# Attention steps: long exponentials written over their scores in PSUM, and the long rest ahead of the short minimum on VectorE

### What is the reference?

```python
scores = (jnp.einsum('bshd,bthd->bhst', q_nope, k_nope) + jnp.einsum('bshd,btd->bhst', q_pe, k_pe)) * scale
scores = jnp.where(causal[None, None], scores, jnp.finfo(scores.dtype).min)
probs = jax.nn.softmax(scores, axis=-1)
out = jnp.einsum('bhst,bthd->bshd', probs, v).reshape(b, s, NH * V_DIM)
```

### Which lines change?

The long exponential is written in place, over its scores in PSUM; its high part and its rest are computed from there, and the two SBUF buffers for it go. TensorE therefore waits for the rest (`lo_ready`) before it writes new long scores into that buffer, in place of the exponential; ScalarE's wait for the rest ahead of a long exponential is dropped. On VectorE the long rest of the step before, and the low part of the weights behind it, move from the end of the step to between the long and the short minimum.

```diff
-        prob = [sb("prob_short", [P, 2, 512], F32), sb("prob_long", [P, 2, S], F32)]
+        prob_short = sb("prob_short", [P, 2, 512], F32)
...
-                    mm = nc.tensor.transpose(flip[:, at], prob[SHORT][:, s % 2, at], ident[:])
+                    mm = nc.tensor.transpose(flip[:, at], prob_short[:, s % 2, at], ident[:])
...
                     if s >= 2:
-                        pe.wait_ge(exp_ready[LONG], s - 1)
+                        pe.wait_ge(lo_ready, s - 1)
                     scores(s, LONG)
...
                 act.wait_ge(shift_ready[kind], s + 1)
-                if s >= 2:
-                    act.wait_ge(lo_ready if kind == LONG else flip_mm, s - 1)
-                nc.scalar.activation(prob[kind][:, s % 2, 0:width(s, kind)], score_of(s, kind), ACT.Exp,
+                if kind == SHORT and s >= 2:
+                    act.wait_ge(flip_mm, s - 1)
+                to = score_of(s, LONG) if kind == LONG else prob_short[:, s % 2, 0:width(s, SHORT)]
+                nc.scalar.activation(to, score_of(s, kind), ACT.Exp,
                                      bias=shift[:, s % (2 * WIN), kind:kind + 1], scale=-1.0).then_inc(exp_ready[kind], 1)
...
-                nc.scalar.activation(prob_hl[:, s % NHL, 0:n], prob[LONG][:, s % 2, 0:n], ACT.Copy).then_inc(hi_ready, 1)
+                nc.scalar.activation(prob_hl[:, s % NHL, 0:n], score_of(s, LONG), ACT.Copy).then_inc(hi_ready, 1)
...
-                nc.vector.tensor_tensor(prob_hl[:, s % NHL, n:2 * n], prob[LONG][:, s % 2, 0:n], prob_hl[:, s % NHL, 0:n],
+                nc.vector.tensor_tensor(prob_hl[:, s % NHL, n:2 * n], score_of(s, LONG), prob_hl[:, s % NHL, 0:n],
                                         ALU.subtract).then_inc(lo_ready, 1)
...
                 if s < STEPS:
                     least(s, LONG)
+                if 1 <= s <= STEPS:
+                    low_long(s - 1)
+                if s < STEPS and s > 0 and high_weights_at(s - 1) and new_pair(w) is not None:
+                    weights_low(new_pair(w))
+                if s < STEPS:
                     least(s, SHORT)
                 t = s - LAG
                 if t >= 0 and t % 2 == 1:
                     outputs(t)
                 if 1 <= s <= STEPS:
                     low_short(s - 1)
-                    low_long(s - 1)
-                if s < STEPS and s > 0 and high_weights_at(s - 1) and new_pair(w) is not None:
-                    weights_low(new_pair(w))
```

### What does the profiler show before the change?

How to read it: one execution, slowest core, us unless ns; L and a number is a source line. 1 busy time by engine, 2 the same in 40 slices (tenths; PEclk the granted TensorE clock), 3 DMA queues, 4 the chain that set the end, 5 groups by cost and what they waited for, 6 DMA issues and landing times. The chain is left out here.

```text
span 1361.9 us, 32734 instructions
## 1 busy us (share of the span) xinstructions
PE 1251.4 (92%) x12968; PEld 816.2 (60%) x12968; DVE 1056.2 (78%) x1643; ACT 966.2 (71%) x1650; POOL 830.9 (61%) x823
## 2 busy tenths in 40 slices
PE   4999997999999999999989999999999997499997
PEld 2555544666767666676766667676676665144443
DVE  5765525999999999999999999999999997532221
ACT  5655626888888888888878888888888886711110
POOL 0124406888878787888778877888888870112122
PEclk9999998999999999999999999999999999699999
DMA  7121115898998999999799999999899899899995
GB/s 276 35 98 63 32 62 134 141 191 166 174 179 151 187 165 183 171 164 177 154 172 179 170 173 167 176 159 193 166 159 165 160 170 156 190 230 250 233 227 128
DMA packets 568375, 222.09 MB, mean 163 GB/s; under 512 B 508896, under 2 KB 548320, under 8 KB 567328
## 3 DMA queue, kind: packets, MB, share of 16 engines
q1 hardware_dynamic: 557392, 194.57, 75.0%
q0 software_dynamic: 10832, 25.45, 7.4%
HBM read 52.17 MB, written 25.17 MB: 57 GB/s over the span
## 5 line engine op out<-in xcount | busy, mean ns | idle before, releaser
L1051 DVE TENSOR_TENSOR prob_hl_sb<-prob_long_sb,prob_hl_sb 128x1024 f16<-128x1024 f32 (+3 forms) x256 | 356.1, 1391 | 0.0
L1045 DVE TENSOR_REDUCE shift_sb<-score_long 128x1 f32<-128x1024 f32 (+3 forms) x256 | 260.0, 1015 | 37.6 <-PE score_long L873 37.3
L944 ACT ACTIVATE prob_long_sb<-score_long,shift_sb 128x1024 f32<-128x1024 f32 (+3 forms) x256 | 245.0, 957 | 54.0 <-DVE shift_sb L1045 53.3
L952 ACT ACTIVATE prob_hl_sb<-prob_long_sb 128x1024 f16<-128x1024 f32 (+3 forms) x256 | 230.6, 901 | 0.2
L1033 POOL TENSOR_TENSOR qf_res<-qf_res,cosT_res 64x512 f32<-64x512 f32 x124 | 189.8, 1531 | 8.5
L1037 POOL TENSOR_TENSOR qf_res<-qf_res,rot_res 64x512 f32<-64x512 f32 x124 | 185.8, 1499 | 9.5
L870 PE MATMUL score_long<-key_hi_res,qh_res 128*128 128x512 f16 (+3 forms) x512 | 176.3, 344 | 4.5 <-PEq L47 3.3
L902 PE MATMUL acc<-ch_res,prob_t_sb 128*128 128x65 f16 x1664 | 177.6, 194 | 1.7 <-DMA prob_t_sb<-prob_hl_sb 1.7
L904 PE MATMUL acc<-ch_res,prob_t_sb 128*128 128x65 f16 x1664 | 177.9, 193 | 0.0
L903 PE MATMUL acc<-cl_res,prob_t_sb 128*128 128x64 f16 x1664 | 177.7, 191 | 0.0
L1019 POOL TENSOR_TENSOR ql_res<-qf_res,qh_res 128x512 f16<-128x512 f32 x124 | 142.4, 1169 | 53.4 <-ACT qh_res L964 53.1
(11 more groups left out here) (228 smaller groups left out, 3201.7 us busy)
## 6 DMA issues: line engine op xcount, KB each, us to landing
rot_res<-qf_res POOLq DMA_DIRECT2D x256, 64.0 KB, 3.2
kept_o<-o_sb SPq DMA_DIRECT2D x32, 512.0 KB, 4.6
o_nat_sb<-kept_o SPq DMA_DIRECT2D x32, 512.0 KB, 6.9
wo_sb<-wo SPq DMA_DIRECT2D x16, 512.0 KB, 4.8
x_sb<-x SPq DMA_DIRECT2D x4, 1024.0 KB, 6.9
y_sb<-x SPq DMA_DIRECT2D x16, 256.0 KB, 3.3
kept_y<-y_sb SPq DMA_DIRECT2D x16, 256.0 KB, 2.0
prob_t_sb<-prob_hl_sb SPq DMA_TRANSPOSE x256, 4.3
```

Source lines behind the costliest of these rows:

```text
L944: nc.scalar.activation(prob[kind][:, s % 2, 0:width(s, kind)], score_of(s, kind), ACT.Exp, bias=shift[:, s % (2 * WIN), kind:kind + 1], sc ...
L952: nc.scalar.activation(prob_hl[:, s % NHL, 0:n], prob[LONG][:, s % 2, 0:n], ACT.Copy).then_inc(hi_ready, 1)
L1045: nc.vector.tensor_reduce(shift[:, s % (2 * WIN), kind:kind + 1], score_of(s, kind), AX.X, ALU.min).then_inc(shift_ready[kind], 1)
L1051: nc.vector.tensor_tensor(prob_hl[:, s % NHL, n:2 * n], prob[LONG][:, s % 2, 0:n], prob_hl[:, s % NHL, 0:n], ALU.subtract).then_inc(lo_rea ...
```

### How long did it take before?

| | us |
|---|---|
| median of three runs | 1362.12 |
| profiled execution, its own time | 1363.9 |
| its span in the trace | 1361.9 |
| busy, whole span: PE / DVE / ACT / POOL | 1251.4 / 1056.2 / 966.2 / 830.9 |
| busy in 200 us of attention (600 to 800): PE / DVE / ACT / POOL | 189.9 / 186.4 / 171.2 / 163.1 |
| TensorE's weight load before short scores waits for ACT's short exponential, 300 to 1140 | 58.3 (93 waits, longest 2.0) |
| ACT waits for DVE's minimum before a long exponential, 300 to 1140 | 48.7 (82 waits, longest 1.9) |
| ACT waits for TensorE's transposes of the short tile, 300 to 1140 | 64.9 (128 waits, longest 1.4) |
| 256-wide short exponential on ACT, mean | 0.467 |
| 64x512 f32 addition on POOL (L1037), shortest / median / longest | 1.259 / 1.286 / 2.175 |

### Faster or slower?

The kernel now needs 2.2% more time.

The changed kernel takes 1390.99 us (median of four runs, 1389.97 to 1395.65), the kernel before beside it 1360.69 us: 1.0225 times as long, 95% interval 1.0186 to 1.0264. In the traces the whole difference lies in attention: the 256 long rests start over 935.2 us before (215.1 to 1150.3) and over 965.5 us after (214.4 to 1179.9), 30.3 us more, where the spans differ by 28.0. Outside these stretches the traces of the eight kernels of this document have 420.7 to 429.3 us, in no order that a change explains, so some microseconds of a difference between whole times can come from there.

What follows compares the result with a forecast made beforehand. TensorE was taken to set most of each step, about 3.64 us. Per four steps, plus 0.75 minus 0.3 to 0.4 gave about plus 0.4 us; 64 times, plus 26 us: 1388 us, range 1358 to 1412.

Steps and rivals of the forecast that it cites:

- the 896 step: Step with the 896-wide long tile, no projection on TensorE: to grow by 0.7 to 0.8 us, once in four.
- Two holds: Short minimum behind the long rest, 3.4 us before next short scores; next long scores await that rest, ending at 3.5 us.
- the wait for the rest: Next long scores, started at 721.93 before, wait until about 723.0 for their buffer; their 1.0 us ends at 3.5 us.
- the old waits for the short exponential: TensorE waits some 2 us per eight-step window, short scores having one PSUM buffer; 0.3 to 0.4 us saved in four steps.
- disturbed: VectorE's 896-wide long rest takes 1923 ns against 1315 for 1024; at the undisturbed slope about 1.08 and 1.21 us.
- The other three steps: In every four steps, those without the 896-wide long tile: they hide VectorE's new order behind the projection, or nearly.

### Why was the prediction right?

The forecast was 1388 us (1358 to 1412), slower; 1390.99 us was measured. The kernel became slower because one step in four, that with the 896-wide long tile and no projection on TensorE (the 896 step below), grew from 2.76 to 3.52 us, counted from the start of its short scores to that of the next. Two holds meet in it. The next long scores overwrite the 1024-wide exponentials and must wait until VectorE has taken their rest, that is their low f16 part; and the short minimum, which the short exponential and the single buffer of short scores depend on, now stands behind that same rest. The two holds and the size of the loss were forecast; where the gain arises, and why the other steps do not grow, the forecast had only in part.

- **What the step costs.** The forecast summed a minimum of 1.09, a rest of 1.21, a minimum of 0.41 and an exponential of 0.47 us with hand-overs to 3.4 us, put the wait for the rest at about the same, 3.5 us, and so took 0.75 us in four steps. The step grew by 0.72 us on average (2.80 to 3.52). With both holds lifted, by the 1024-wide exponentials in SBUF and the short work first in that one step, the step was back at 2.75 us and the kernel took 1341.14 us: 1390.99 - 1341.14 = 49.9 us, or 0.78 us in four steps.
- **That both holds count.** With only the 1024-wide exponentials moved to SBUF the kernel took 1386.38 us, 4.6 us less, and TensorE waited 68.4 us for short exponentials where it had waited 62.0 us for rests (over the same 840 us). With only the short work put first in the 896 step it took 1427.13 us, since the rest then came 0.5 us later. Neither part undone alone brings the time back. The forecast had the two nearly equal; the wait for the rest is the one that ends later, by about 0.2 us (3.52 us for the step against 3.32 with that wait gone, 699.99 to 703.31 in the sample). That should give some 13 us in 64 steps; attention did become 10 us shorter in the traces, and the rest of the span 5 us longer, which leaves the 4.6.
- **What is gained.** The forecast credited 0.3 to 0.4 us in four steps, out of the old waits for the short exponential, for rests that are no longer stretched. The kernel with both holds lifted is 22.3 us faster than the one before (1341.14 against 1363.43 beside it), 0.35 us in four steps, so the size was right. The place is one that the forecast did not name: the last step of a window, 3.92 us on average before and 3.37 after. In 12 windows it was 4.63 us, because a stretched rest and the stretched low part of the weights stood ahead of its minima. And the cleared rests are not the only way to it: with VectorE's new order alone, exponentials in SBUF, these steps took 3.30 us; with the old order and GpSimd's rotation cut to 8 columns they took 3.55, and that kernel 1345.73 us against 1360.15. No run here separates the two in the changed kernel. With both holds lifted VectorE had 106 us less busy time than before (1056.2 to 950.6), for a gain of 22.
- **What was left unnamed.** The forecast called the rests "disturbed" and did not say by what. It is GpSimd's arithmetic in SBUF: a 896-wide rest that started while GpSimd had 1.04 us of it still to do took 1.99 us in place of 1.08. With one input in PSUM the rests keep to 1.21 us for 1024 columns and 1.08 for 896: in the changed kernel 156 rests ran beside GpSimd's arithmetic, for 133 us together, and none was more than 3 ns above its clean time. The Trainium skill, page "SBUF — State Buffer", section "Who interferes with whom", states that a VectorE instruction with two SBUF inputs contends with a GpSimd instruction that reads SBUF, and that one with at most one SBUF input outside the two-port modes does not. The traces agree on both.
- **The other three steps.** The forecast had them "hide the new order behind the projection, or nearly". They did not grow by more than 0.09 us on average, but the reason holds only for those that have a projection: the last step of a window has none, and it became shorter. TensorE's waits for the short exponential came to 6.8 us in 840, all steps together.
- **The order and the place together.** The order alone, with SBUF buffers, took 1403.02 us; the place alone, with the old order, 1608.57 us. The place needs the order: without it long scores and VectorE's work take turns in nearly every step.

Sum as measured from the distances of the short scores: plus 0.72 for the 896 step, minus 0.27 for the last step of a window (0.55 us once in eight steps), plus 0.05 for the step before that one (3.83 to 3.92 once in eight), so about 0.50 us in four steps, against 30.3 / 64 = 0.47 us between the kernels; the forecast said 0.4. The two totals above, 0.78 and 0.35 us, give no separate check of the sum, since both are measured from the same kernel with both holds lifted.

### What carries over to other kernels?

Writing a result over its input saves a buffer and ties the producer of the next input to the last reader of the result; look where that reader stands in the order of its own engine, in the step where the producer has least else to do. Price a reordering in each kind of step by itself, and list every wait that ends there: lifting the later of two nearly equal waits shows next to nothing (4.6 us here), lifting both shows all (50 us). An engine's relief counts only as far as another engine waited for it: 106 us less work for VectorE came with a gain of 22 us.

### What did the runs show of the hardware?

- A long rest with both inputs in SBUF that starts while a GpSimd operation on SBUF is running stands still until that operation is done, less 0.13 us. In the kernel with the new order alone, 72 rests started with over 0.25 us of such an operation left; each took its clean time plus what was left, less 0.12 to 0.13 us. A GpSimd operation that starts during the rest costs the rest nothing (58 rests, at most 13 ns) and is held up itself. One rest of the kernel before shows both sides:

```profile
744.49 2.92 POOL L1033 TENSOR_TENSOR qf_res<-qf_res,cosT_res 64x512 f32<-64x512 f32 x2
747.48 1.88 POOL L1037 TENSOR_TENSOR qf_res<-qf_res,rot_res 64x512 f32<-64x512 f32 x1
```

```profile
746.68 1.55 DVE L1051 TENSOR_TENSOR prob_hl_sb<-prob_long_sb,prob_hl_sb 128x768 f16<-128x768 f32 x1
```

GpSimd's first pair had 0.73 us left when the rest started, and the rest took 1.55 us against 0.95; GpSimd's next addition started with 0.75 us of the rest left, and took 1.88 us against 1.27. The Trainium skill's page "SBUF — State Buffer", section "SBUF: two separate sides", calls this an exclusive lock that the instruction which starts first gets; the traces agree. On average that 64x512 addition took 1497 ns before and 1272 after the change.

- In a quiet stretch the place of the input makes no difference to VectorE: the 1024-wide rest takes 1215 ns from SBUF (rotation cut) and 1213 ns from PSUM.
- ScalarE is slightly faster in place in PSUM: the 1024-wide exponential takes 1088 ns against 1117, its copy to f16 1025 against 1056.
- GpSimd's transfers for the rotation (L1012, L1013) took 3.2 us from issue to landing before and 2.1 after (medians, 300 to 1140 us). This goes with VectorE's order and not with the place of the exponentials: 2.0 us with the new order and exponentials in SBUF, 3.0 with the old order and exponentials in PSUM. It is not the rotation's arithmetic either, as with that cut to 8 columns it was 3.2. What in the order does it stays open.
